# Merging the tokenizer loop of a ViT tower with its recurrence, norm and router loop, on one core

**Profiler page.** How to read it: one execution, slowest core, us unless ns; L and a number is a source line. 1 busy time by engine, 2 the same in 40 slices (tenths; PEclk the granted TensorE clock), 3 DMA queues, 4 the chain that set the end, 5 groups by cost and what they waited for, 6 DMA issues and landing times. The chain is left out here.

```text
span 3360.4 us, 52420 instructions
## 1 busy us (share of the span) xinstructions
PE 2493.9 (74%) x18448; PEld 1699.8 (51%) x18448; DVE 1842.0 (55%) x4020; ACT 1454.4 (43%) x2642; POOL 1024.1 (30%) x1018
## 2 busy tenths in 40 slices
PE   6888788888888988878755555555555518999899
PEld 3555555555555555555433333333333316777699
DVE  4765756657557476575544444444444426666511
ACT  4544544545445454454333333333333315666500
POOL 4322223222222332223223333333333352433300
PEclk9899898998989989989866666666666659999955
DMA  3011010110100101100001111111111014444365
GB/s 127 9 49 48 7 51 9 49 48 11 47 28 30 51 9 49 48 7 13 23 21 38 37 36 37 38 38 38 38 38 38 29 48 127 128 134 136 95 170 159
DMA packets 91075, 179.47 MB, mean 53 GB/s; under 512 B 10268, under 2 KB 63688, under 8 KB 87512
## 3 DMA queue, kind: packets, MB, share of 16 engines
q1 hardware_dynamic: 74264, 129.06, 12.4%
q0 software_dynamic: 16576, 47.01, 4.1%
HBM read 106.08 MB, written 69.94 MB: 52 GB/s over the span
## 5 line engine op out<-in xcount | busy, mean ns | idle before, releaser
L508 POOL TENSOR_TENSOR hid_l<-full,hid_h 128x384 f16<-128x384 f32 x192 | 180.3, 939 | 791.7 <-DVE hid_h L762 791.7
L320 PE MATMUL bank<-x_h,wah 128*128 128x384 f16 x1056 | 357.5, 339 | 16.5 <-DVE x_l L739 16.5
L321 PE MATMUL bank<-x_l,wah 128*128 128x384 f16 x1056 | 356.3, 337 | 0.0
L322 PE MATMUL bank<-x_h,wal 128*128 128x384 f16 x1056 | 356.0, 337 | 0.0
L320 PE MATMUL bank<-hid_h,wah 128*128 128x384 f16 x768 | 266.5, 347 | 90.4 <-issue 81.2
L762 DVE CAST hid_h<-full 128x384 f16<-128x384 f32 x384 | 154.6, 418 | 319.9 <-ACT full L674 317.5
L674 ACT ACTIVATE full<-bank,col 128x384 f32<-128x384 f32 x384 | 211.5, 581 | 134.0 <-DVE hid_l L765 66.1
L322 PE MATMUL bank<-hid_h,wal 128*128 128x384 f16 x768 | 266.3, 347 | 0.0
L321 PE MATMUL bank<-hid_l,wah 128*128 128x384 f16 x768 | 264.8, 345 | 0.0
L680 ACT ACTIVATE full<-bank,col 128x384 f32<-128x384 f32 x144 | 82.4, 581 | 363.2 <-PE bank L322 362.9
L1383 POOL DMA_INDIRECT chosen_rows<-ey,goes_to x156 | 155.3, 995 | 254.4 <-DVE eshare L1520 194.0
(11 more groups left out here) (285 smaller groups left out, 7162.2 us busy)
## 6 DMA issues: line engine op xcount, KB each, us to landing
raw<-patches SPq DMA_DIRECT2D x24, 1152.0 KB, 6.8
xs<-sorted_rows SPq DMA_DIRECT2D x78, 258.0 KB, 2.8
yt<-chosen_rows SPq DMA_DIRECT2D x32, 576.0 KB, 4.9
table<-positions SPq DMA_DIRECT2D x24, 384.0 KB, 5.8
tokens_dram<-z SPq DMA_DIRECT2D x24, 384.0 KB, 2.7
hin<-tokens_dram SPq DMA_DIRECT2D x24, 384.0 KB, 3.9
residual_dram<-lres SPq DMA_DIRECT2D x24, 384.0 KB, 4.3
eres<-residual_dram SPq DMA_DIRECT2D x24, 384.0 KB
```

What stands on the lines that cost most here:

```text
L320: pe.matmul(o, wh, xh, start=(k == 0), stop=False)
L321: pe.matmul(o, wh, xl, start=False, stop=False)
L322: mm = pe.matmul(o, wl, xh, start=False, stop=(k == len(terms) - 1))
L508: pool.tensor_tensor(hid_l[:, c, m, :], full[:, plan_full[part][stage, c, m][0], :], hid_h[:, c, m, :], ALU.subtract).then_inc(S[stage + " ...
```

**Starting point.**

| | before |
|---|---|
| time, median of 3 runs | 3360.67 us (3359.58 to 3362.21) |
| time of the profiled execution | 3361.99 us |
| its span | 3360.4 us |
| busy: TensorE, VectorE, ScalarE, GpSimd | 2493.9, 1842.0, 1454.4, 1024.1 us |
| from the start to the last scatter of the layer stage | about 2738 us |

**Computes.**

```python
# 16 images, 3x384x384; D = 256; 576 patches of 16x16 an image
h = patches @ conv_w + conv_b; h = layer_norm(h, ln_w, ln_b) + sinusoidal
identity = h
h = ffn(h)                                  # 256 -> 1024, gelu, -> 256
h = windowed_attention(h)                   # 8 heads, windows of 64
h = h + identity
h = ffn(h) + h                              # same weights
h = concat([cls_tok, h], axis=1)            # 577 rows an image
# minGRU, two layers, a recurrence along the 577 rows of an image
h = h + mingru(mingru(layernorm(h), W0, b0), W1, b1)
f = layernorm(h)
p = softmax(relu(f @ router_w1 + router_b1) @ router_w2 + router_b2)   # 6 experts
top_w, top_i = top_k(p, 2)
h = h + sum(softmax(top_w)[c] * expert[top_i[c]](f) for c in (0, 1))   # three matmuls an expert
```

**Change tried.** The tables TOKENIZER and LAYER become one table, ORDER. A layer stage works on the token tile that the same step or the one before it has finished. The tokens stay in SBUF in `hin`, where the recurrence's result is added in place; the store to DRAM and the load from it are gone. The loops are written out. The square root of the tokenizer's norm goes from ScalarE (Sqrt, then a reciprocal on VectorE) to a power of -0.5 on GpSimd. The rings are shorter: one tile of patches, one of states, one of rows to scatter, one of squares. The recurrence's and the router's weights are split in the first block, where all three position tables are now loaded too. The expert weights are loaded and split when the expert pass begins, where the padding rows are written too. In the last stage GpSimd adds the two expert rows, and TensorE only transposes the sum.

```diff
-LAYER = [("mean1", 1, 0), ("gru0", 0, 0), ("mean2", -1, 0), ("gru0", 0, 1), ("var1", 1, 0), ("split0", 0, 0), ("var2", -1, 0),
...
+ORDER = [
+    token("up0", 1, 0, 3), layer("mean2", 0), token("down0", 0, 0, 1), layer("var2", 0), token("down0", 0, 1, 2),
+    layer("rstd2", 0), layer("mean1", 1), token("up0", 1, 3, 5), layer("var1", 1), token("query_key", 0),
+    layer("router1", 0), layer("rstd1", 1), token("value", 0), layer("router2", 0), token("up0", 1, 5, 8),
+    layer("rows", 0), token("score", 0), layer("gru0", 1, 0), token("down0", 1, 0, 1), layer("gru0", 1, 1),
+    layer("rank", 0), layer("scatter0", 0), token("patches", 0, ahead=1), token("down0", 1, 1, 2), layer("split0", 1),
+    token("turn", 0), token("mix", 0), layer("gru1", 1, 0), token("query_key", 1), layer("gru1", 1, 1),
+    layer("scatter1", 0), token("proj", 0), token("value", 1), layer("mixed", 1), token("score", 1), layer("mean2", 1),
...
+]
-                    run_parts(pe, steps, stages, settle)
+                    for stage, t, lo, hi in entries():
-                            sp.dma_start(tok[:, :, bass.ds((CH * i + c) * N, N)], z[:, c, :, :]).then_inc(tokens_stored[c], 16)
-                    sp.dma_start(hin[:, k % 3, :, :], tok[:, :, (k - 1) * N:k * N]).then_inc(token_loaded[k % 3], 16)
 # the expert pass, VectorE
+                    for n, a in weight_parts:
+                        dve.wait_ge(E["weight_hi"], n + 1)
+                        dve.scalar_tensor_tensor(wel[:, a:a + EXPERTS * D], staged[:, n % 3, :], WS, weh[:, a:a + EXPERTS * D],
+                                                 ALU.mult, ALU.subtract).then_inc(E["weight_lo"], 1)
 # the last stage, TensorE and GpSimd
-                                for c in range(TOP):
-                                    mm = pe.matmul(o[:, j * QUARTER:(j + 1) * QUARTER], yt[:, h % 3, j, c, m * P:m * P + P],
-                                                   idf[0:QUARTER, 0:QUARTER], start=(c == 0), stop=(c == TOP - 1))
+                                mm = pe.transpose(o[:, j * QUARTER:(j + 1) * QUARTER], ys[:, h % 2, j, m * P:m * P + P],
+                                                  idf[0:QUARTER, 0:QUARTER])
+                        pool.tensor_tensor(ys[:, h % 2, :, :], yt[:, h % 2, :, 0, :], yt[:, h % 2, :, 1, :], ALU.add).then_inc(paired, 1)
```

More of the change, by code:

```diff
@@ L116, in parts_of @@
[L116 to L148, removed]
@@ L153, with layer @@
-TOKENIZER_SIGNALS = {
+def layer(stage, c, m=0, behind=1):
+    return stage, c, m, m + 1, -behind
+ORDER = [
[6 more added lines that the diff above has]
+    layer("scatter1", 0), token("proj", 0), token("value", 1), layer("mixed", 1), token("score", 1), layer("mean2", 1),
+    token("up1", 0, 0, 6), layer("var2", 1), token("turn", 1), layer("rstd2", 1), token("up1", 0, 6, 8), token("mix", 1),
+    layer("router1", 1), token("down1", 0, 0, 1), layer("router2", 1), token("proj", 1), layer("rows", 1),
+    token("down1", 0, 1, 2), token("conv", 0, ahead=1), token("patches", 1, ahead=1), layer("rank", 1),
+    layer("scatter0", 1), layer("mean1", 0, behind=0), token("up1", 1, 0, 2), token("var", 0, ahead=1),
+    layer("var1", 0, behind=0), token("up1", 1, 2, 8), token("rstd", 0, ahead=1), layer("rstd1", 0, behind=0),
+    layer("scatter1", 1), token("down1", 1, 0, 1), layer("gru0", 0, 0, behind=0), token("down1", 1, 1, 2),
+    layer("gru0", 0, 1, behind=0), token("conv", 1, ahead=1), layer("split0", 0, behind=0), token("up0", 0, 0, 1, ahead=1),
+    token("var", 1, ahead=1), layer("gru1", 0, 0, behind=0), token("up0", 0, 1, 4, ahead=1), token("rstd", 1, ahead=1),
+    layer("gru1", 0, 1, behind=0), token("up0", 0, 4, 8, ahead=1), layer("mixed", 0, behind=0),
+]
@@ new lines, in entries, with width, pieces, groups @@
+def entries():
+    for i in range(-1, STEPS + 1):
+        for stage, c, lo, hi, ahead in ORDER:
+            t = CH * (i + ahead) + c
+            if stage in GROUPS and 0 <= t < TILES:
+                yield stage, t, lo, hi
+            elif stage not in GROUPS and 0 <= t + 1 <= TILES:
+                yield stage, t + 1, lo, hi
+def width(k):
+    return N if k else CLS
+def pieces(k):
+    return [(j, j * P, P) for j in range(BLOCKS)] if k else [(0, 0, CLS)]
+def groups():
+    for stage, k, lo, hi in entries():
+        if stage in GROUPS:
+            for n in range(lo, hi):
+                yield stage, k, n
+        elif stage in ("gru0", "gru1"):
+            yield stage + "_gate", k, lo
+            yield stage + "_hid", k, lo
+        elif stage == "rows":
+            for j, _, _ in pieces(k):
+                yield stage, k, j
+        elif stage not in ("split0", "mixed", "scatter0", "scatter1"):
+            yield stage, k, 0
@@ L154, with rounds @@
+def rounds(users, places, filled=None):
+    plan, held, uses = {}, {}, dict(filled or {p: 0 for p in range(places)})
+    for n, g in enumerate(users):
+        p = n % places
+        uses[p] += 1
+        plan[g] = (p, uses[p], held.get(p))
+        held[p] = g
+    return plan, uses
+ROUTE_STEPS = 17
+SIGNALS = {
     "raw_hi": 1, "raw_lo": 1, "conv_out": M, "var_out": 1, "inverse": 1, "rstd_out": 1,
-    "table_biased": M, "residual": M, "x0_hi": 1, "x0_lo": 1, "up0_out": MH, "up0_hi": MH, "up0_lo": MH // 2, "up0_lo_odd": MH // 2, "down0_out": M,
+    "residual": M, "x0_hi": 1, "x0_lo": 1, "up0_out": MH, "up0_hi": MH, "up0_lo": MH // 2, "up0_lo_odd": MH // 2, "down0_out": M,
@@ L197, in width @@
[L197 to L217, removed]
@@ L241 @@
[L241 to L249, removed]
 EXPERT_LAG2, EXPERT_LAG3, EXPERT_AHEAD = 1, 2, 1
@@ L292, in build_program, with weight @@
         bank = [whole.enter_context(nc.psum_tensor("bank%d" % b, [P, 512], F32)) for b in range(8)]
[L294 to L297, removed]
         bank_full = [sem("bank_full%d" % b) for b in range(8)]
[L299 to L312, removed]
+        S = {n: sem(n) for n in (*SIGNALS, "halfway")}
+        def weight(block, at_column, k, width, a, b):
+            return block[:, at_column + k * width + a:at_column + k * width + b]
         def bias(table, name, m, a=0, b=P):
@@ L323, in product, with at, after, scatters @@
             return mm
-        plan_a, filled = rotate(TOKENIZER, list(range(8)), steps, has=lambda stage, n: stage != "patches")
-        plan_full, _ = rotate(TOKENIZER, list(range(RING)), steps, has=lambda stage, n: stage in FULL_USERS)
[L328 to L332, removed]
-            with eng.Fori(0, repeats - 1) as i:
-                part(i, "body")
-            part(repeats - 1, "last")
+        def at(name, t, n=0):
+            return SIGNALS[name] * t + n + 1
+        def after(eng, name, t, n=0):
+            if t >= 0:
+                eng.wait_ge(S[name], at(name, t, n))
+        def scatters(k):
+            return 16 * BLOCKS * (k // 2) + 16 * (1 if k % 2 == 0 else BLOCKS)
+        plan, filled = rounds(groups(), 8)
+        plan_full, _ = rounds([g for g in groups() if g[0] in FULL_USERS], RING)
+        plan_square, _ = rounds([(s, k, 0) for s, k, _, _ in entries() if s in ("mean1", "mean2")], 1)
         with ExitStack() as ctx:
             wah, wal = sb(ctx, "wah", [P, WA_COLS], F16), sb(ctx, "wal", [P, WA_COLS], F16)
-            raw = sb(ctx, "raw", [P, CH, KP * N])
-            table = sb(ctx, "table", [P, CH, M * N])
-            pat_h = sb(ctx, "pat_h", [P, CH, KP * N], F16)
-            pat_l = sb(ctx, "pat_l", [P, CH, KP * N], F16)
-            z = sb(ctx, "z", [P, CH, M, N])
+            wbh, wbl = sb(ctx, "wbh", [P, WB["expert1"]], F16), sb(ctx, "wbl", [P, WB["expert1"]], F16)
+            table = sb(ctx, "table", [P, POSITIONS, M * N])
+            raw = sb(ctx, "raw", [P, KP * N])
+            pat_h, pat_l = sb(ctx, "pat_h", [P, KP * N], F16), sb(ctx, "pat_l", [P, KP * N], F16)
+            z = sb(ctx, "z", [P, M, N])
             res = sb(ctx, "res", [P, CH, M, N])
@@ L398, in _ @@
                 def _(act):
-                    for n, (a, size) in enumerate(WA_PARTS):
+                    for n, (hi, _, _, _, a, size) in enumerate(parts):
                         if n == 0:
@@ L437, in _ @@
                     pool.memset(ones[:, :], 1.0 / D).then_inc(consts_made, 1)
-                    pool.memset(epsc[:, :], EPS).then_inc(consts_made, 1)
-                    pool.memset(scale[:, :], WS).then_inc(consts_made, 1)
-                    for t in (kexp_h, kexp_l, vexp_h, vexp_l):
-                        pool.memset(t[:], 0.0).then_inc(consts_made, 1)
+                    for t, value in ((kexp_h, 0.0), (kexp_l, 0.0), (vexp_h, 0.0), (vexp_l, 0.0), (minus_half, -0.5), (chance, -1.0),
+                                     (above, 1.0), (ones_h, 1.0), (part_half, 0.5), (half_c, 0.5)):
+                        pool.memset(t[:], value).then_inc(consts_made, 1)
+                    pool.iota(number_i[:], [[1, EXPERTS]], base=0, channel_multiplier=0).then_inc(consts_made, 1)
```

(157 more changed lines are left out.)

1466 lines of the change are left out of this document (617 added, 849 removed).

**Outcome.** Faster: a run takes 5.9% less time than it did.

| | before | after |
|---|---|---|
| time, median | 3361.27 us (3359.58 to 3362.21) | 3163.93 us (3163.3 to 3165.39) |
| span of the profiled execution | 3360.4 us | 3163.5 us |
| start of the last scatter of routed rows | 2737.2 us | 2592.95 us |
| start of the first store of an expert's rows | 2797.38 us | 2653.93 us |

The ratio is 0.9414 (95% interval 0.9398 to 0.943): 197 us less, where 681 us less was forecast. The three stretches of the table say where. Up to the last scatter 144 us went, from there to the first expert store 1 us came (60.2 us before, 61.0 us after), and from there to the end 53 us went (563.0 to 509.6 us). The last two stretches came out much as forecast or better; the first was to give some 640 us.

The account below looks back on a forecast made before the run. The prediction took TensorE, 70 us a tile at 83% busy, to bound the merged loop, with VectorE close behind. 3360 - 672 (loop) + 45 (given back) - 55 (last stage) = 2678 us; predicted 2680 us, between 2540 and 2890 us.

Parts of the forecast that it names:

- TensorE's work of 70 us a tile at full clock, VectorE's of 64 us: Merged loop: busy times of both stages added, TensorE 55 plus 15 us scaled by clock, VectorE 45 plus 19 us.
- Work of one part fills the waits of the other, 84 us a tile (TensorE 83% busy): Merged loop: a tile takes 84 us instead of 70 plus 42, 28 us less, 672 us over 24 tiles.
- the allowance: Merged loop: 14 us a tile beyond TensorE's 70 us of work, from taking it as 83% busy.
- its strongest way to a slower kernel: Merged loop: in-order waits add up, norm and router chains block TensorE and VectorE; 115 us a tile, 3425 us; slower 0.03.
- ScalarE's wait in the layer stage: Layer stage before the change: TensorE and ScalarE were said to stand waiting for the norm's halves and squares.
- VectorE as the pace: Merged loop: VectorE, at 64 us a tile, was called close behind TensorE's 70 us.
- The terms that were given back: Losses set against the merged loop's 672 us: about 10, 20 and 15 us, 45 us in the sum.
- The first block: Start of the kernel: about 10 us lost to more weights and position tables.
- the start and end of the loop: Merged loop: 20 us lost where the last tiles' chains run out alone.
- The start of the experts: Before the experts: 15 us lost because their weights now have to be loaded and split first.
- The last stage, 55 us less: Last stage: about 55 of some 175 us go; GpSimd's 32 additions take 60 us, transfers need about 105 us.
- half as many products: Last stage: of TensorE's 768 float32 products, half as many remain.

**Why the prediction was wrong.**

**Main cause.** The merged loop takes 104 us a tile instead of the 84 us forecast, and the largest cause found is that TensorE and VectorE stand behind GpSimd's program order at the layer norms. GpSimd makes two small additions for each norm, and in its program they come after patch splits, scatters and splits of other tiles. TensorE waited 282 of 1800 us, 16 us a tile, for the addition in front of the mean. With the norms' sums made by TensorE itself the kernel took 2923.7 us instead of 3163.9, 240 us less; with the additions then put back on GpSimd as unused work it took 2938.6 us, so waiting for them costs, not having them made. With only the first norm's addition moved up in GpSimd's program, and no work changed, it took 3081.8 us, 82 us less. The 240 us are half of what was missed: the kernel took 484 us more than the 2680 forecast.

**TensorE's work of 70 us a tile at full clock, VectorE's of 64 us.** The forecast added the busy times of the two stages. The trace after has 67 us (77 us at a clock of 0.87) and 64 us. Right.

**Work of one part fills the waits of the other, 84 us a tile (TensorE 83% busy).** This step failed, and no row stood behind the 83%. It allowed TensorE 14 us a tile beyond its work, for idle time and a lower clock; it was 37 us, of which 27 us are idle. A tile became 8 us shorter than 70 plus 42 us, not 28, and up to the last scatter the kernel gained 144 us instead of some 640. Interleaving the tables puts each engine's small steps for one tile among large steps for another, and each of them is reached only when the engine has come through all in front. The page's idle shares could not show that: GpSimd is busy 29% of the loop and still was late. In one step a tile was complete at 1217 us, and the addition for its mean started 16.8 us later, behind the next patches' split and three scatters of another tile, while TensorE stood idle 13.6 us.

**Why the allowance was too small.** In the layer stage alone, before the change, TensorE already waited 167 of 840 us for the same addition, and at 42 us a tile that is 8 us. The forecast took this for time that other work would fill. But TensorE goes through its own program in order too: while it waits at the mean, the tokenizer's products behind it wait as well. In the merged loop the wait doubled to 16 us a tile, some 4 of which are for VectorE to finish the tile (76 us in 19.5 tiles remained when TensorE made the sums). The forecast named this way (both engines blocked in turn on the norm and router chains) as its strongest way to a slower kernel, at 115 us a tile, and the loop came out between the two. The forecast also read ScalarE's wait in the layer stage as one for halves and squares; that wait's row, 247.9 us, is for VectorE's centred tile.

The Trainium skill, TensorE: Matmul & The Clock Gate, in "Architectural detail: the array is 16× 32×32, not 1× 128×128", says that ScalarE's, VectorE's and GpSimd's queues are strict first in, first out. The trace agrees: the addition's data was ready at 1217 us, GpSimd was idle 7.5 us in the meantime, and the addition ran at 1234 us, right behind the scatters.

**VectorE as the pace.** VectorE's 64 us were called close behind TensorE. With 8 of its instructions a tile made twice it was busy 124 us longer, and the kernel took 60 us more; with 8 of GpSimd's made twice GpSimd was busy 197 us longer, and the kernel took 112 us more. Nearness in busy time did not decide.

**The terms that were given back.** A tile 8.1 us shorter would make 194 us over 24 tiles; up to the last scatter 144 us went, so 50 us were given back where 30 were forecast. The first block: the first convolution product starts at 43.2 instead of 27.6 us, 16 us where 10 were forecast. That leaves some 34 us for the start and end of the loop, forecast 20 (an estimate, by difference). The start of the experts: 1 us where 15 were forecast. The weights' split on VectorE (six pieces, ending at 2634.7 us) runs beside GpSimd's writing of the padding rows and the first load of rows, and TensorE's first expert product at 2635.4 us waited for that load.

**The last stage, 55 us less.** From the first expert store to the end, 53 us less were measured. The 32 additions take 57.5 us, forecast 60. The forecast's half as many products was wrong: 192 records are left of 768, a quarter, since a product leaves two records in these traces and a transpose one. It did not matter, as TensorE no longer sets the pace there (39 us busy, 73 us waiting for GpSimd): a piece takes 3.5 us, with the DMA engines busy 0.88 of the time. The Trainium skill, GPSIMD Engine Reference, "3.1 Elementwise — side-by-side cycle accounting", has VectorE about twice as fast (1.96 times) in a float32 addition of 2048 elements. The trace agrees in the direction: here one of 128x384 took 0.99 us on GpSimd and 0.54 us on VectorE.

**What stays open.** The other half of the miss, 244 us. With the norms' sums on TensorE the last scatter starts at 2351 us, where the forecast's terms give 2095 us. A tile still takes 92.2 us, 8 us above the forecast, which is 197 us over 24 tiles. TensorE is busy 76 us of it at a clock of 0.92, and the largest waits left are for VectorE's mixed state (76 of 1800 us), for GpSimd's inverse root (47 us) and for the attention's low half (39 us). No run separates these. That the remaining clock loss follows from the idle time is argued from its going from 0.87 to 0.92 as the waits shrank, and was not tried by itself; the added products keep TensorE busier too. Nor is it shown how the 225 us part into the additions' lateness and their own 1.0 us each in the chain. Nor were the shorter rings tried.

**What to carry to other kernels.**

When two stages are merged, add up the busy times for the floor, but price each short step that one engine makes for another by what stands in front of it in that engine's program, and by what stands behind the wait in the waiting engine's. A two-operand sum that feeds a matmul can be two accumulating matmuls: here the busy time of the mean's matmuls went from 79.8 to 93.6 us over the whole kernel, and that of the variance's from 40.2 to 75.3 us, and a hop and a queue less came with it. When one wait is removed and the next instruction on the same queue takes it over, the order is at fault and not the instruction. Putting the removed work back unused tells the waiting for it from the work.

**What was not expected of the hardware.**

The least busy of the four engines, GpSimd at 29% of the loop, was the one whose program order cost the most that was found. What a microsecond on it costs depends on who waits for it: four additions a tile that nobody used (105 us busy more) cost 15 us, and 8 hidden-layer subtractions a tile made twice (197 us busy more) cost 112 us.

In that last run VectorE's casts of the hidden layer took 586 ns instead of 444 in the mean, and VectorE was busy 103 us longer, with the same instructions. In one step a cast with no GpSimd subtraction beside it took 0.36 us, one beside such a subtraction 1.06 us. So the price of work added to GpSimd in such a run is not GpSimd's alone.
